# The last full group of a graph layer: its first tile in a bank of its own, and the short group's message sum moved ahead of its layer one

## The chip, the cores and the metric

One core of one Trainium2 chip runs the kernel. The metric is device time in microseconds (us) of one execution. All times are in us unless marked ns. Engines are named as the profile names them: PE is TensorE (PEld its weight loads), DVE is VectorE, ACT is ScalarE, POOL is GpSimd, SP is SyncE.

## The reference

There are 50000 nodes and 25000 edges of 128 features each; the edges are sorted by target node.

```python
msg = relu(x[src] + edge_attr)
agg = segment_sum(msg, dst, num_segments=50000)
h = x + agg
h = relu(relu(h @ W1 + b1) @ W2 + b2)      # W1 is 128 x 256, W2 is 256 x 128
out = layernorm(x + h)                      # over the 128 features of a node
```

## The kernel before

The nodes are cut into 131 groups. Groups 0 to 129 have 384 nodes, in three tiles of 128. Group 130 has the last 80 nodes, in one tile. The code calls group 130 `LAST` and group 129 `END`. Every engine has one program, written out by hand in program order, and engines meet only at semaphores. What an engine does next is therefore fixed by its own list, even where a later entry could already run.

A group g passes through these steps, given with the function and the line at which the trace records it:

- DVE adds edge attributes to gathered source rows (`add_edge_attr`, L609). ACT takes the relu, rounded, as the high part (`high_part`, L765). DVE forms the rest as the low part (`low_part`, L616) and a 0/1 matrix from the targets (`select`, L582 to L592).
- PE transposes x into a PSUM bank (`turn_x`, L859) and adds the messages by matmuls with the high and low parts (`sum_messages`, L886). The bank is `hT_ps` for all groups but 1, 2 and 3, which have banks of their own (`bank_of`). ACT copies the bank to SBUF (`copy_hT`, L771).
- PE does layer one in two halves (`hidden_sum`, L922). ACT adds the bias and takes the relu, one instruction for each half (`hidden`, L777). PE does layer two (`output_sum`, L930): for each half h a matmul for each tile into `h2_ps[g % 2]`, with one signal, `h2_summed`, after the last matmul of the second half.
- DVE adds the bias (`add_bias`, L632), then relu and x (`add_x`, L646), then takes the statistics, one instruction for each tile (`statistics`, L653), and merges them (`aggregate`, L662). ACT takes the square root (`deviation`, L782), DVE the reciprocal (L668) and the shift (L673). The scaled rows y come from ACT (`normalize`, L796) and POOL (L549, and L573 for the last groups), or for group 130 from DVE (`normal_tile`, L680), and SP stores them.

PE's list for a group g is `hidden_sum(g)`, `turn_x(g+1)`, `sum_messages(g+1)`, `output_sum(g)` for both halves. So the sum of group 130 stands between layer one and layer two of group 129. Its matmuls wait for `msg_lo_ready` of group 130.

DVE's list around the end is: for group 128 `add_bias(128)`, `low_part(130)`, `add_x(128)`, statistics and merge of 128; then, for group 129, reciprocal and shift of groups 127 and 128, `add_bias(129)`, `add_x(129)`, statistics and merge of 129; then `add_bias(130)`, reciprocal and shift of 129, and the rest of group 130.

ACT's list for group 129 is: both halves of `hidden(129)`, `deviation(127)`, `copy_hT(130)`, the first tile of y of group 126, `deviation(128)`, the second tile of y of 126; then both halves of `hidden(130)`, two tiles of y of 128, `deviation(129)`.

Of the kernel before, what the change touches and what calls it, by code (L numbers as in the profile page):

```python
# [7 lines left out]
ALU = mybir.AluOpType  # L8
# [7 lines left out]
T = 3  # L16
# [23 lines left out]
EB, XB, ZB, YB, SB = 6, 6, 8, 6, 8  # L40
# [10 lines left out]
def partitions(g, c):  # L51
    return LP if g == c["LAST"] else 128


def tiles(g, c):
    return LT if g == c["LAST"] else T
# [380 lines left out]
def main_path(nc, x, pairs, edge_attr, out, c, sb, sem, checks):  # L437

    D = x.shape[1]
    GROUPS, LAST, HC = c["GROUPS"], c["LAST"], c["HC"]  # L440
    ident, eps_col, b2_sb, node_in_range = c["ident"], c["eps_col"], c["b2_sb"], c["node_in_range"]
    w1_sb, b1_sb, w2_sb = c["w1_sb"], c["b1_sb"], c["w2_sb"]
    src_of, dst_of = c["src_of"], c["dst_of"]
    hT_ps, h1T_ps, h2_ps = c["hT_ps"], c["h1T_ps"], c["h2_ps"]
    R, END = c["R"], LAST - 1
    src_ps = c["prep_ps"][0][:, 0:K * R].rearrange("p (k r) -> p k r", k=K)
    dst_ps = c["spare_ps"][:, 0:K * R].rearrange("p (k r) -> p k r", k=K)

    bank_of = {1: c["prep_ps"][1], 2: c["spare_ps"], 3: c["prep_ps"][0]}

    def sum_bank(g):

        return bank_of[g].rearrange("p (t n) -> p t n", t=BANK_TILES) if g in bank_of else hT_ps

    x_sb, pre_msg, x_loaded, ea_loaded = c["x_sb"], c["pre_msg"], c["x_loaded"], c["ea_loaded"]

    x_src, sel, end_sel, last_sel = c["x_src"], c["sel"], c["end_sel"], c["last_sel"]
# [4 lines left out]
    h1T = sb("h1T", [128, HC, T, 128])  # L462
    h2 = sb("h2", [128, 2, T, D])
    z = sb("z", [128, ZB, T, D])
    y = sb("y", [128, YB, T, D])
    stats = sb("stats", [128, SB, T, 6])
# [15 lines left out]
    h2_summed = sem("h2_summed")  # L482
    h2_ready = sem("h2_ready")
    z_ready = sem("z_ready")
    stats_ready = sem("stats_ready")
# [11 lines left out]
    def inside(g):  # L497

        return 0 <= g < GROUPS
# [77 lines left out]
    def main_vector(dve):  # L577
# [41 lines left out]
        def whole_part(g):  # L619
# [3 lines left out]
            nc.vector.tensor_scalar(msg_whole[:, WHOLE[g], :], pre_msg[:, g % EB, ks.start, :], 0.0, None,  # L623
                                    ALU.max).then_inc(msg_lo_ready, 1)

        def add_bias(g):

            p, n = partitions(g, c), tiles(g, c)
            if g == 0:
                dve.wait_ge(c["b2_loaded"], 16)  # L630
            dve.wait_ge(h2_summed, g + 1)
            nc.vector.tensor_tensor(h2[0:p, g % 2, 0:n, :], h2_ps[g % 2][0:p, 0:n, :], b2_sb[0:p, :, :].to_broadcast([p, n, D]),  # L632
                                    ALU.add).then_inc(h2_ready, 1)

        def z_free(g):

            if g >= ZB:
                dve.wait_ge(y_ready, g - ZB + 1)
                if g - ZB >= POOL_FROM:
                    dve.wait_ge(y_tile_ready, g - ZB - POOL_FROM + 1)  # L640

        def add_x(g):

            p, n = partitions(g, c), tiles(g, c)
            dve.wait_ge(h2_ready, g + 1)
            nc.vector.scalar_tensor_tensor(z[0:p, g % ZB, 0:n, :], h2[0:p, g % 2, 0:n, :], 0.0, x_sb[0:p, g % XB, 0:n, :],  # L646
                                           ALU.max, ALU.add).then_inc(z_ready, 1)

        def statistics(g):
            p = partitions(g, c)  # L650
            dve.wait_ge(z_ready, g + 1)
            for t in range(tiles(g, c)):
                last = nc.vector.bn_stats(stats[0:p, g % SB, t, :], z[0:p, g % ZB, t, :])  # L653
            last.then_inc(stats_ready, 1)
# [10 lines left out]
        def reciprocal(g):  # L665
            p, n = partitions(g, c), tiles(g, c)
            dve.wait_ge(std_ready, g + 1)
            nc.vector.reciprocal(rstd[0:p, g % SB, 0:n], std[0:p, g % SB, 0:n]).then_inc(rstd_ready, 1)  # L668

        def shifts(g):  # L670
            p, n = partitions(g, c), tiles(g, c)
            dve.wait_ge(rstd_ready, g + 1)
            nc.vector.scalar_tensor_tensor(shift[0:p, g % SB, 0:n], mean_var[0:p, g % SB, 0:n, 0], -1.0, rstd[0:p, g % SB, 0:n],  # L673
                                           ALU.mult, ALU.mult).then_inc(shift_ready, 1)
# [44 lines left out]
        for g in range(2, LAST):  # L719
            if g == END:  # L720
                for done in (g - 2, g - 1):
                    reciprocal(done)
                    shifts(done)
            add_bias(g)
            if inside(g + 2):
                low_part(g + 2)
            add_x(g)
            if inside(g - 2) and g < END:
                reciprocal(g - 2)
            statistics(g)  # L730
            if inside(g - 2) and g < END:
                shifts(g - 2)
            z_free(g + 1)
            if inside(g + 3):
                select(g + 3)
            aggregate(g)
            if inside(g + 3):
                add_edge_attr(g + 3)
            if g in TARGETS_FOUND:
                checks["find_targets"](dve, TARGETS_FOUND.index(g))  # L740
            if g == TARGETS_CHECKED:
                checks["check_targets"](dve)
            if g == CHECKED + 1:
                checks["set_general"](dve)
# [106 lines left out]
    def main_tensor(pe):  # L851
        def turn_x(g):

            p = partitions(g, c)
            pe.wait_ge(x_loaded[g % XB], (g // XB + 1) * 16)
            for t in range(tiles(g, c)):
                if t == 1 and g not in bank_of:
                    pe.wait_ge(sel_ready, g - 1)
                nc.tensor.matmul(sum_bank(g)[:, t, 0:p], x_sb[0:p, g % XB, t, :], ident[0:p, 0:p], is_transpose=True,  # L859
                                 start=(t == 0), stop=False, skip_group_check=True)  # L860

        def sum_messages(g, only=None):

            n = tiles(g, c)
            if g in bank_of:
                pe.wait_ge(sel_ready, g - 1)
            for i, ks in enumerate(parts(g, c)):
                if only not in (None, i):
                    continue
                pe.wait_ge(msg_lo_ready, parts_to(g, c) + i + 1)  # L870
                for k in range(ks.start, ks.stop):
                    if g == LAST:
                        p0, p1, tile = 0, LP, last_sel[:, :]
                    elif g == END:
                        p0, p1 = (0, WP) if k == 0 else (END_LO, END_LO + END_WP)
                        tile = end_sel[:, k, :]
                    else:
                        p0, p1, tile = LO[k], LO[k] + WP, sel[:, g % EB, k, :]
                    cols = tile.rearrange("p (t q) -> p t q", t=n)[:, :, 0:p1 - p0]
                    final = i == len(parts(g, c)) - 1 and k == ks.stop - 1  # L880
                    if g in WHOLE and i == 1:
                        last = nc.tensor.matmul(sum_bank(g)[:, 0:n, p0:p1], msg_whole[:, WHOLE[g], :], cols.bitcast(FP32),  # L882
                                                start=False, stop=final, skip_group_check=True)
                        continue
                    for part in (msg_hi, msg_lo):
                        last = nc.tensor.matmul(sum_bank(g)[:, 0:n, p0:p1], part[:, g % EB, k, :], cols,  # L886
                                                start=False, stop=final, skip_group_check=True)
            if only in (None, len(parts(g, c)) - 1):
                last.then_inc(hT_summed, 1)
# [26 lines left out]
        def hidden_sum(g):  # L916
            p, n = partitions(g, c), tiles(g, c)
            pe.wait_ge(hT_copied, g + 1)
            for h in range(HC):
                if h == 1 and inside(g - 2):  # L920
                    pe.wait_ge(h2_ready, g - 1)
                nc.tensor.matmul(h1T_ps[h][:, 0:n, 0:p], w1_sb[:, h * 128:(h + 1) * 128], hT[:, 0:n, 0:p],  # L922
                                 start=True, stop=True).then_inc(h1_summed, 1)

        def output_sum(g, h):

            p = partitions(g, c)
            pe.wait_ge(h1_ready, g * HC + h + 1)
            for t in range(tiles(g, c)):
                last = nc.tensor.matmul(h2_ps[g % 2][0:p, t, :], h1T[:, h, t, 0:p], w2_sb[:, h, :],  # L930
                                        start=(h == 0 and t == 0), stop=(h == HC - 1), skip_group_check=True)
            if h == HC - 1:
                last.then_inc(h2_summed, 1)

# [13 lines left out]
        for g in (1, 2):  # L948
# [8 lines left out]
            sum_messages(g + 1)  # L957
            output_sum(g, 1)
        for g in range(3, GROUPS):
            hidden_sum(g)  # L960
            if inside(g + 1):
                turn_x(g + 1)
                sum_messages(g + 1)
            if g == CHECKED:
                checks["sum_flags"](pe)
            for h in range(HC):
                output_sum(g, h)
# [379 lines left out]
```

## Time and profile before

| | |
|---|---|
| median of three runs | 475.73 us (475.53 to 476.36) |
| the profiled execution's own time | 475.52 us |
| its span, first to last instruction | 473.8 us |
| around the span | 1.72 us |
| PE busy | 458.1 us, 97% of the span |
| DVE, ACT, POOL busy | 92%, 84%, 77% |
| mean granted clock of PE | 0.988 |

A row of the timeline gives the start, the time it covers, the engine, the line, the operation with output and input, the number of instructions merged into the row, and in brackets the idle time of that engine before it and what ended it. Matmuls overlap each other, so a row of several matmuls is longer than what it adds to the chain; the chain of work shows what each piece adds.

### The profile page before, as it was taken

Reading aid. Unit: us, or ns where it says so; the run is one execution under the profiler, and the core shown is the slowest. Engines: PE = TensorE matmul, PEld = TensorE weight load, DVE = VectorE, ACT = ScalarE, POOL = GpSimd, SP = SyncE. Lnnn points to the kernel's source line nnn. Section 1 sums busy time; section 2 is a strip of 40 time slices with the busy share of each in tenths; the row PEclk is TensorE's granted clock in tenths of the full one; section 3 lists DMA queues with packets and bytes.
Section 4 is the critical chain, followed back from the end, with each engine's and each line's share of the span. In section 5 each row is a group of like instructions: output and inputs, shape, how many; then the busy total and the mean of one; then the engine's idle time right before and its main releaser. Section 6 shows DMA issues by size and latency. Waiting matters only on the chain.

```text
span 473.8 us, 10533 instructions
## 1 busy us (share of the span) xinstructions
PE 458.1 (97%) x3033; PEld 378.9 (80%) x3033; DVE 434.8 (92%) x1761; ACT 395.7 (84%) x924; POOL 366.5 (77%) x403
## 2 busy tenths in 40 slices
PE   7779999999999999999999999999999999999994
PEld 5658888888788888888888888888888888888883
DVE  5649999999999999999999999999999999999996
ACT  2339888889888888888988888888989888888885
POOL 6536888888877777787888888888888888888843
PEclk9979999999999999999999999999999999999998
DMA  5626666666667666766666666666666666666632
GB/s 126 183 57 174 201 189 200 191 197 191 198 175 208 183 199 191 200 188 190 199 193 198 191 200 191 199 191 198 188 198 186 206 182 201 187 200 188 194 113 86
DMA packets 83613, 86.80 MB, mean 183 GB/s; under 512 B 11767, under 2 KB 79252, under 8 KB 83556
## 3 DMA queue, kind: packets, MB, share of 16 engines
q1 hardware_dynamic: 74388, 68.76, 46.2%
q0 software_dynamic: 8496, 17.38, 14.1%
q8 instruction: 23, 0.38, 0.4%
q14 instruction: 34, 0.28, 0.2%
q10 hardware_dynamic: 672, 0.00, 0.1%
HBM read 60.51 MB, written 25.60 MB: 182 GB/s over the span
## 4 chain that ended last, share of the span: by engine, by line
PE 95%; another core or an unknown queue 1%; DVE 1%; ACT 1%; DMA 1%; issue 0%; ACTq 0%; DVEq 0%
PE h_ps L930 37%; PE h1T_ps L922 36%; PE hT_ps L886 12%; PE hT_ps L859 9%; DMA dst_next<-in_dst_dram 1%; PE h1T_ps L413 0%; ACT h1T L777 0%; PE prep_ps L423 0%; ACT hT L771 0%; DVE stats L653 0%; ACT std L782 0%; DVE z L646 0%; PE prep_ps L882 0%; PE prep_ps L912 0%
## 5 line engine op out<-in xcount | busy, mean ns | idle before, releaser
L115 POOL DMA_INDIRECT x_src<-in_x_dram,src_of x256 | 269.9, 1054 | 84.5 <-issue 58.1
L930 PE MATMUL h_ps<-w_sb,h1T 128*128 128x128 f32 x1564 | 198.4, 276 | 0.8 <-issue 0.5
L922 PE MATMUL h1T_ps<-hT,w_sb 128*128 128x384 f32 (+1 forms) x524 | 191.6, 488 | 4.9 <-ACT hT L771 4.9
L777 ACT ACTIVATE h1T<-h1T_ps,b_sb 128x384 f32<-128x384 f32 (+1 forms) x262 | 151.8, 580 | 49.5 <-issue 32.9
L930 PEld LDWEIGHTS h_ps<-w_sb,h1T 128*128 128x128 f32 x1564 | 186.4, 193 | 1.2 <-issue 0.7
L922 PEld LDWEIGHTS h1T_ps<-hT,w_sb 128*128 128x128 f32 x524 | 89.9, 192 | 40.3 <-ACT hT L771 4.8
L796 ACT ACTIVATE y<-z,shift,rstd 128x128 f32<-128x128 f32 x261 | 113.6, 482 | 0.6 <-DVE shift L673 0.5
L632 DVE TENSOR_TENSOR h<-h_ps,b_sb 128x384 f32<-128x384 f32 x131 | 72.7, 555 | 26.3 <-PE h_ps L930 15.2
L549 POOL TENSOR_SCALAR y<-z,rstd,shift 128x128 f32<-128x128 f32 x123 | 85.4, 694 | 13.5 <-DVE shift L673 9.1
L653 DVE BATCH_NORM_STATS2 stats<-z 128x6 f32<-128x128 f32 x391 | 88.7, 282 | 0.1
L859 PEld LDWEIGHTS hT_ps<-ident,x_sb 128*128 128x128 f32 (+1 forms) x379 | 49.5, 142 | 39.6 <-issue 22.8
L592 DVE TENSOR_TENSOR sel<-node_in_range,dst_of 128x432 fp32r<-128x432 f32 x127 | 76.2, 600 | 0.0
L646 DVE SCALAR_TENSOR_TENSOR z<-h,x_sb 128x384 f32<-128x384 f32 x131 | 72.2, 551 | 0.0
L886 PE MATMUL hT_ps<-sel,msg_hi 128*128 128x216 f32 x250 | 71.2, 310 | 0.0
L771 ACT ACTIVATE hT<-hT_ps 128x384 f32<-128x384 f32 x128 | 62.6, 489 | 1.5 <-PE hT_ps L900 1.4
L886 PE MATMUL hT_ps<-sel,msg_lo 128*128 128x216 f32 x250 | 62.3, 276 | 0.0
L859 PE MATMUL hT_ps<-ident,x_sb 128*128 128x128 f32 (+1 forms) x379 | 62.1, 272 | 0.0
L765 ACT ACTIVATE msg_hi<-pre_msg 128x256 fp32r<-128x256 f32 (+1 forms) x132 | 54.3, 412 | 8.4 <-DVE pre_msg L609 4.5
L616 DVE SCALAR_TENSOR_TENSOR msg_lo<-pre_msg,msg_hi 128x256 fp32r<-128x256 f32 (+1 forms) x132 | 54.2, 410 | 4.3 <-ACT msg_hi L765 4.0
L609 DVE TENSOR_TENSOR pre_msg<-pre_msg,x_src 128x256 f32<-128x256 f32 (+1 forms) x135 | 57.7, 428 | 0.0
L886 PEld LDWEIGHTS hT_ps<-sel,msg_lo 128*128 128x128 f32 x250 | 48.0, 192 | 0.0
L886 PEld LDWEIGHTS hT_ps<-sel,msg_hi 128*128 128x128 f32 x250 | 47.8, 191 | 0.0
(133 smaller groups left out, 183.8 us busy)
## 6 DMA issues: line engine op xcount, KB each, us to landing
x_sb<-in_x_dram SPq DMA_DIRECT2D x130, 192.0 KB
out_dram<-y SPq DMA_DIRECT2D x130, 192.0 KB
pre_msg<-in_edge_attr_dram SPq DMA_DIRECT2D x130, 128.0 KB
x_src<-in_x_dram,src_of POOLq DMA_INDIRECT x256
w_sb<-in_w_dram SPq DMA_DIRECT2D x2, 128.0 KB
dst_rows<-in_dst_dram SPq DMA_DIRECT2D x1, 97.7 KB
x_src<-in_x_dram,first_pairs POOLq DMA_INDIRECT x4, 2.8
b_sb<-in_b_dram SPq DMA_DIRECT2D x1, 64.0 KB, 3.0
```

Of the source, the lines that this page charges most:

```text
L115: nc.gpsimd.indirect_dma_start(out=c["x_src"][:, g % EB, k, :], out_offset=None, in_=x, in_offset=bass.IndirectOffsetOnAxis(ap=index, axis ...
L549: nc.gpsimd.tensor_scalar(y[:, g % YB, 2, :], z[:, g % ZB, 2, :], rstd[:, g % SB, 2:3], shift[:, g % SB, 2:3], ALU.mult, ALU.add).then_inc ...
L592: nc.vector.tensor_tensor(sel[:, g % EB, :, :], node_in_range[:, :, :].to_broadcast([128, K, T * WP]), dst_of[:, g - FIRST_ROW:g - FIRST_R ...
L632: nc.vector.tensor_tensor(h2[0:p, g % 2, 0:n, :], h2_ps[g % 2][0:p, 0:n, :], b2_sb[0:p, :, :].to_broadcast([p, n, D]), ALU.add).then_inc(h ...
L646: nc.vector.scalar_tensor_tensor(z[0:p, g % ZB, 0:n, :], h2[0:p, g % 2, 0:n, :], 0.0, x_sb[0:p, g % XB, 0:n, :], ALU.max, ALU.add).then_in ...
L653: last = nc.vector.bn_stats(stats[0:p, g % SB, t, :], z[0:p, g % ZB, t, :])
L777: nc.scalar.activation(h1T[:, h, 0:n, 0:p], h1T_ps[h][:, 0:n, 0:p], ACT.Relu, bias=b1_sb[:, h:h + 1]).then_inc(h1_ready, 1)
L796: return nc.scalar.activation(y[0:p, g % YB, t, :], z[0:p, g % ZB, t, :], ACT.Identity, bias=shift[0:p, g % SB, t:t + 1], scale=rstd[0:p, ...
L859: nc.tensor.matmul(sum_bank(g)[:, t, 0:p], x_sb[0:p, g % XB, t, :], ident[0:p, 0:p], is_transpose=True, start=(t == 0), stop=False, skip_g ...
L886: last = nc.tensor.matmul(sum_bank(g)[:, 0:n, p0:p1], part[:, g % EB, k, :], cols, start=False, stop=final, skip_group_check=True)
L922: nc.tensor.matmul(h1T_ps[h][:, 0:n, 0:p], w1_sb[:, h * 128:(h + 1) * 128], hT[:, 0:n, 0:p], start=True, stop=True).then_inc(h1_summed, 1)
L930: last = nc.tensor.matmul(h2_ps[g % 2][0:p, t, :], h1T[:, h, t, 0:p], w2_sb[:, h, :], start=(h == 0 and t == 0), stop=(h == HC - 1), skip_ ...
```

## The change

The short group gets a PSUM bank of its own for its sum (`spare_ps`, used before only in the preparation and by group 2), and PE's list for group 129 is now `turn_x(130)`, `sum_messages(130)`, `hidden_sum(129)`, `output_sum(129)`. The first tile of layer two of group 129 goes to another bank (`end_ps`, in `prep_ps[1]`), with a signal of its own after its second half. DVE takes group 129 in two parts, tile 0 and then tiles 1 and 2, each through bias, x and statistics; then one merge. The counts of `h2_summed`, `h2_ready` and `z_ready` for group 130 go up by one.

```diff
-    bank_of = {1: c["prep_ps"][1], 2: c["spare_ps"], 3: c["prep_ps"][0]}
+    bank_of = {1: c["prep_ps"][1], 2: c["spare_ps"], 3: c["prep_ps"][0], LAST: c["spare_ps"]}
+    end_ps = c["prep_ps"][1][:, 0:D]
...
+        def end_parts():
+
+            for i, ts in enumerate((slice(0, 1), slice(1, T))):
+                dve.wait_ge(h2_summed, END + 1 + i)
+                nc.vector.tensor_tensor(h2[:, END % 2, ts, :], h2_ps[END % 2][:, ts, :] if i else end_ps.rearrange("p (t n) -> p t n", t=1),
+                                        b2_sb[:, :, :].to_broadcast([128, ts.stop - ts.start, D]), ALU.add).then_inc(h2_ready, 1)
+                dve.wait_ge(h2_ready, END + 1 + i)
+                nc.vector.scalar_tensor_tensor(z[:, END % ZB, ts, :], h2[:, END % 2, ts, :], 0.0, x_sb[:, END % XB, ts, :],
+                                               ALU.max, ALU.add).then_inc(z_ready, 1)
+                dve.wait_ge(z_ready, END + 1 + i)
+                for t in range(ts.start, ts.stop):
+                    last = nc.vector.bn_stats(stats[:, END % SB, t, :], z[:, END % ZB, t, :])
+            last.then_inc(stats_ready, 1)
...
                 for done in (g - 2, g - 1):
                     reciprocal(done)
                     shifts(done)
+                end_parts()
+                aggregate(g)
+                continue
             add_bias(g)
...
-                last = nc.tensor.matmul(h2_ps[g % 2][0:p, t, :], h1T[:, h, t, 0:p], w2_sb[:, h, :],
-                                        start=(h == 0 and t == 0), stop=(h == HC - 1), skip_group_check=True)
+                alone = g == END and t == 0
+                tile = end_ps if alone else h2_ps[g % 2][0:p, t, :]
+                last = nc.tensor.matmul(tile, h1T[:, h, t, 0:p], w2_sb[:, h, :],
+                                        start=(h == 0 and (t == 0 or (g == END and t == 1))), stop=(h == HC - 1), skip_group_check=True)
+                if alone and h == HC - 1:
+                    last.then_inc(h2_summed, 1)
...
         for g in range(3, GROUPS):
+            if g == END:
+                turn_x(LAST)
+                sum_messages(LAST)
             hidden_sum(g)
-            if inside(g + 1):
+            if g < END:
                 turn_x(g + 1)
                 sum_messages(g + 1)
```

## Rows read from the trace of the kernel before

**Rows 1.** The page's chain that ended last: its shares of the span by engine.

```profile
PE 95%; another core or an unknown queue 1%; DVE 1%; ACT 1%; DMA 1%; issue 0%; ACTq 0%; DVEq 0%
```

**Rows 2.** The same chain in order of time, end: start, us added, what (count).

```profile
462.94 1.31 PE h1T_ps L922 x4
...
464.26 0.58 ACT h1T L777
464.85 0.18 ACT std L782
...
465.16 0.38 ACT y L796
465.54 0.19 ACT std L782
...
465.75 0.19 DVE rstd L668
...
465.97 0.21 DVE shift L673
```

**Rows 3.** Timeline, weight loads and matmuls of groups 129 and 130, and their ACT.

```profile
462.66 0.95 PEld L922 LDWEIGHTS h1T_ps<-hT,w_sb 128*128 128x128 f32 x4
...
463.62 1.23 ACT L777 ACTIVATE h1T<-h1T_ps,b_sb 128x384 f32<-128x384 f32 x2 [0.53 <-PE h1T_ps L922]
...
464.07 0.19 PEld L886 LDWEIGHTS hT_ps<-last_sel,msg_hi 128*128 128x128 f32 x1 [0.18 <-issue]
...
464.29 1.42 PEld L930 LDWEIGHTS h_ps<-w_sb,h1T 128*128 128x128 f32 x12
464.32 1.58 PE L930 MATMUL h_ps<-w_sb,h1T 128*128 128x128 f32 x12
...
466.56 0.66 PE L930 MATMUL h_ps<-w_sb,h1T 128*80 128x128 f32 x4 [0.26 <-ACT h1T L777]
```

**Rows 4.** Timeline, DVE from the bias of group 128 to the last y.

```profile
462.97 0.56 DVE L632 TENSOR_TENSOR h<-h_ps,b_sb 128x384 f32<-128x384 f32 x1 [0.59 <-PE h_ps L930]
463.45 0.28 DVE L616 SCALAR_TENSOR_TENSOR msg_lo<-pre_msg,msg_hi 128x128 fp32r<-128x128 f32 x1
...
466.10 0.55 DVE L632 TENSOR_TENSOR h<-h_ps,b_sb 128x384 f32<-128x384 f32 x1
466.68 0.76 DVE L646 SCALAR_TENSOR_TENSOR z<-h,x_sb 128x384 f32<-128x384 f32 x1
467.47 0.68 DVE L653 BATCH_NORM_STATS2 stats<-z 128x6 f32<-128x128 f32 x3
468.29 0.32 DVE L662 BATCH_NORM_AGGREGATE mean_var<-stats 128x2 f32<-128x6 f32 x3
468.52 0.25 DVE L632 TENSOR_TENSOR h<-h_ps,b_sb 80x128 f32<-80x128 f32 x1
...
469.26 0.28 DVE L646 SCALAR_TENSOR_TENSOR z<-h,x_sb 80x128 f32<-80x128 f32 x1
469.57 0.29 DVE L653 BATCH_NORM_STATS2 stats<-z 80x6 f32<-80x128 f32 x1
...
470.82 0.34 DVE L680 TENSOR_SCALAR y<-z,rstd,shift 80x128 f32<-80x128 f32 x1
```

**Rows 5.** Groups of instructions, forms apart: count | busy us, mean ns | idle before.

```profile
L632 DVE TENSOR_TENSOR h<-h_ps,b_sb 128x384 f32<-128x384 f32 x130 | 72.5, 557 | 26.3 <-PE h_ps L930 15.2 <-remote 5.1 <-issue 2.7
L646 DVE SCALAR_TENSOR_TENSOR z<-h,x_sb 128x384 f32<-128x384 f32 x130 | 71.9, 553 | 0.0
```

**Rows 6.** Timeline, POOL: the y of groups 127 and 128.

```profile
465.72 2.04 POOL L573 TENSOR_SCALAR y<-z,rstd,shift 128x128 f32<-128x128 f32 x4 [0.19 <-DVE shift L673]
```

**Rows 7.** Timeline, PE after an idle of 1.14 us and after one of 4.60 us.

```profile
5.39 1.68 PE L423 MATMUL prep_ps<-dst_rows_f,row_holds 125*128 125x201 f32 x4 [1.14 <-DVE row_holds L366]
...
26.52 2.93 PE L922 MATMUL h1T_ps<-hT,w_sb 128*128 128x384 f32 x4 [4.60 <-ACT hT L771]
```

**Rows 8.** Stretches: us, busy (instructions) of PE, PEld, DVE, ACT, POOL, clock, DMA.

```profile
5.00:6.00 1.00, 0.61 (x2) 0.64 (x3) 0.75 (x3) 0.20 (x1) 0.39 (x1) 1.00 0.35 83
...
26.00:28.00 2.00, 1.48 (x3) 0.87 (x4) 0.56 (x1) 0.47 (x1) 0.96 (x2) 0.50 0.00 0
```

More of the change, by code:

```diff
@@ L630, in add_bias @@
                 dve.wait_ge(c["b2_loaded"], 16)
-            dve.wait_ge(h2_summed, g + 1)
+            dve.wait_ge(h2_summed, g + 1 + (g == LAST))
             nc.vector.tensor_tensor(h2[0:p, g % 2, 0:n, :], h2_ps[g % 2][0:p, 0:n, :], b2_sb[0:p, :, :].to_broadcast([p, n, D]),
@@ L644, in add_x @@
             p, n = partitions(g, c), tiles(g, c)
-            dve.wait_ge(h2_ready, g + 1)
+            dve.wait_ge(h2_ready, g + 1 + (g == LAST))
             nc.vector.scalar_tensor_tensor(z[0:p, g % ZB, 0:n, :], h2[0:p, g % 2, 0:n, :], 0.0, x_sb[0:p, g % XB, 0:n, :],
@@ L650, in statistics @@
             p = partitions(g, c)
-            dve.wait_ge(z_ready, g + 1)
+            dve.wait_ge(z_ready, g + 1 + (g == LAST))
             for t in range(tiles(g, c)):
```

## The prediction

> **What bounds the kernel now.** I read the page's chain first: 95% of the span is TensorE work that follows on TensorE work [rows 1]. For almost all of the span a microsecond of TensorE is a microsecond of time. The change touches only the end, so the second view is the same chain in order of time, from layer one of group 129 on [rows 2]. The reader is to see where TensorE leaves the chain. It leaves at 464.24, when layer one of group 129 ends (462.94 + 1.31). From there the end is set by ScalarE and VectorE: the second half of hidden(129), the deviation of 127, the copy of group 130's sum, one tile of y and the deviation of 128, with nothing idle between, until VectorE gets the reciprocal of 128 at 465.75. Its shift ends at 466.18. The third view is the timeline of VectorE [rows 4], where its bias of group 129 starts at 466.10, in the shadow of that shift. Layer two of group 129 had ended at 465.90 (464.32 + 1.58) [rows 3]. So VectorE took group 129 late because of its own list, 0.20 after TensorE was done. From there VectorE and ScalarE hand on to each other until the last y ends at 471.16. Two readings follow. Whatever delays layer one of group 129 delays the end one for one, as ScalarE's list behind it has no gap. And an earlier signal for the first tile of group 129 finds VectorE busy.
>
> **The move of the sum.** On TensorE the same three small matmuls (one transpose, two sums) stand in another place; no DMA is issued by them, and no step on the queues of SP or POOL is moved. The new bank costs nothing: nothing has written or read it since group 2. The dropped wait for a free z buffer is for a group eight before and long met. What costs is a wait that the old place had hidden. The two sum matmuls need the low part of group 130. On VectorE that instruction stands behind the bias of group 128, and this one waits for layer two of group 128: it starts at 462.97 after 0.59 of idle that TensorE ended, and the low part follows from 463.45 to 463.73 [rows 4]. In the old place the sum's weights were loaded at 464.07, 0.34 after that, so the wait was free; layer one of 129 covered it. In the new place TensorE finishes layer two of 128 at 462.94 [rows 2], transposes the 80 rows, and then stands until 463.73, with everything left on its list behind that wait: layer one and two of 129 and all of 130. ScalarE waits for it with hidden(129) and all that is behind it in its list, VectorE with the reciprocals of 127 and 128, POOL with the y of 127 and 128.
>
> When does layer one start then? Release to first weight load is 0.02 to 0.05 in the chain's own hand-overs (464.24 to 464.26 for one [rows 2]); I take 0.03. From the first weight load of the sum to that of the work behind it is 0.22 (464.07 to 464.29 [rows 3]). So the weights of layer one are loaded at 463.73 + 0.03 + 0.22 = 463.98 instead of 462.66 [rows 3]: **1.32 later**. From below: if the two sums drain as fast as the chain shows four bigger ones, about 0.1 less, 1.2. From above: a first ScalarE half that starts 0.1 later behind a TensorE that had stood, 1.45. I take 1.32 because it comes from the same three matmuls.
>
> Layer two of 129 loses the filler between it and layer one, but it starts only when the first half of hidden(129) is there. That half began 0.96 after layer one's first weights (462.66 to 463.62) and takes 0.58 [rows 2, 3]: 463.98 + 0.96 + 0.58 = 465.52, then 1.58, so it ends near 467.1, with tile 0 some 0.5 earlier (four of the twelve matmuls come after it). VectorE ends the shift of 128 at 466.18 + 1.32 = 467.50 and would begin the first part at about 467.42. Both parts are ready by then, as before.
>
> **The split on VectorE.** It adds one bias and one add of x; statistics stay three. One-tile forms take 0.25, 0.28 and 0.29 [rows 4], three-tile forms 0.557 and 0.553 [rows 5]; in a line between them two tiles take 0.405 and 0.417. So the bias takes 0.25 + 0.405 instead of 0.557, 0.10 more, and x 0.28 + 0.417 instead of 0.553, 0.14 more. Start to start, with 0.03 from a result to the next that needs it: bias 0.28, x 0.31, statistics about 0.21 until the next bias, which waits for nothing; then 0.435, 0.447 and 0.49 + 0.14 for two statistics and the wait before the merge. That is 2.31 from first bias to merge. Now it is 2.19 (466.10 to 468.29 [rows 4]), with an x of 0.76 in it, 0.21 over the mean of 0.553 [rows 5]; POOL's four tiles of y run beside it, 465.72 to 467.76 [rows 6]. As these move by about the same 1.3, both smaller adds of x fall beside them again; at 0.76 / 0.553 that is 0.11 and 0.16 more. So 2.31 to 2.58 against 2.19: 0.12 to 0.39 later. I take **0.30**, nearer the upper end, as POOL's run would cover the first add whole and the second for most of its length. The merge, group 130 and the store follow as now: group 130's layer two ended at 467.22 [rows 3], 1.30 ahead of its bias at 468.52 [rows 4], and moves by no more than that bias does.
>
> A page speaks against the split. The Trainium skill, "Perfetto Trace Analysis", section Optimizing Scalar/DVE Operations, gives each VectorE instruction a fixed overhead of about 60 ns on SBUF and 125 ns on PSUM and advises larger operations on a full engine. By its figures the two added instructions would cost an estimated 0.19 in place of 0.24 and the sum would fall by 0.05; the rows above are used.
>
> **Sum.** 1.32 + 0.30 = 1.62 on the profiled execution's 475.52: 477.14. That execution is 0.21 under the median of the runs shown, 475.73, on which it would be 477.35. I put 477.2. From the bounds: 1.2 + 0.12 = 1.3 gives 476.8, 1.45 + 0.39 = 1.84 gives 477.6 on the median.
>
> **Rivals.** *The parts start early* (not slower). VectorE reaches the first part before tile 0 is summed, so that one tile is done while TensorE still works on the other two. It decides if the shift of 128 ends before about 466.6, 0.9 ahead of what I work out. Then the merge comes some 0.2 earlier than with one part, and if POOL's run is over or not yet begun the 0.21 on x goes too: 1.2 - 0.2 - 0.2 = 0.8, so 476.3 to 476.5, no difference that can be told. For it: TensorE is delayed at its source. Against: ScalarE's list puts the deviations of 127 and 128 behind the same delayed layer one [rows 2]. The Trainium skill, same page and section, has this rule: breaking up instructions may let work complete sooner where VectorE holds others up without being saturated. Chance 0.13.
>
> *The wait is not paid.* Only the three matmuls' own time stands ahead of layer one, some 0.4 from transpose to the second sum, plus the split: 0.4 + 0.3, 476.2 to 476.4. It needs a low part that is ready by 463.1. Against: the bias of 128 cannot start before TensorE's result, and the low part follows it in the list [rows 4]. Chance 0.06.
>
> *The clock falls.* TensorE's new idle of some 0.6 could halve its granted clock. After an idle of 4.60 the clock stood at 0.50, which is 1.2 GHz, and layer one took 2.93 [rows 7, 8]. Then layer two of 129 would end about 3.3 later than now, and with the split 478.8 to 479.0. Against: after an idle of 1.14 the clock stood at 1.00, which is 2.4 GHz [rows 7, 8]. Chance 0.06.
>
> *The start moves.* Engines stand for about 5 us near 22, where VectorE's bias waits 5.1 for something that the profile does not name [rows 5], and a changed program could shift that either way by a microsecond or more. Nothing before group 129 is changed. Chance 0.05, half each way.
>
> **How the numbers follow.** Forecast 0.70. What can be told from no change is 0.2%, 0.95 us: 474.8 to 476.7. Slower by more: the forecast, less 0.02 for its lower edge, with the clock and half of the moved start: 0.76. Within: the first two rivals and that edge: 0.21. Faster: 0.03. The range, 475.9 to 478.4, takes in the forecast with its bounds, the first two rivals and the spread of the runs (0.8); it leaves out the clock and most of the moved start.
>
> **What would show it.** Right: TensorE idle for some 0.5 ahead of the first sum matmul of group 130, ended by VectorE's low part; first weights of layer one of 129 near 463.98; the reciprocal of 128 near 467.1, still released by ScalarE; both parts back to back with no wait for TensorE; the first merge of 129 near 469.9; last y near 472.4 to 472.8. Wrong: no such idle, or a first part that waits for TensorE, or a clock under 1.00 between 464 and 467.

## The result, and the profile after

| | before | changed |
|---|---|---|
| median of 19 runs each, us | 475.53 (474.42 to 476.36) | 477.01 (476.07 to 477.99) |
| ratio, 95% interval | | 1.0034 [1.0026, 1.0042] |
| profiled execution, us | 475.52 | 476.25 |
| its span, us | 473.8 | 474.5 |
| mean granted clock of PE | 0.988 | 0.992 |

The changed kernel is slower by 1.48 us, or 0.34%, and the interval of the ratio lies clear of 1. 477.2 was forecast.

The span grew by 0.7 only. The profiled execution of the changed kernel happened to reach group 128 earlier: its layer one begins at 458.57, and at 459.33 in the kernel before. No entry in the engines' lists ahead of that point was changed, and the last section shows that this start wanders from execution to execution. So the traces are compared from there on. The yardstick is the time from the first matmul of layer one of group 128 to the end of the last y: 471.16 - 459.33 = 11.83 before, 471.89 - 458.57 = 13.32 now, **1.49 more**. That agrees with the 1.48 of the medians.

The chain of the changed kernel, in order of time, with start, us added, engine, tile and line (the counterpart of [rows 2]):

```profile
462.21 0.56 DVE h L647
462.77 0.21 DVE msg_lo L617
462.98 0.14 issue
463.12 0.39 PE spare_ps L904 x2
463.50 1.38 PE h1T_ps L940 x4
464.88 0.02 issue
464.91 0.58 ACT h1T L795
...
466.39 0.19 DVE rstd L683
...
466.79 0.21 DVE h L631
...
468.49 0.50 DVE stats L638 x2
468.99 0.02 issue
469.01 0.33 DVE mean_var L677 x3
...
471.55 0.34 DVE y L695
```

In the kernel before, TensorE held this end of the chain until layer one of group 129 had ended [rows 2]. Now the chain goes over VectorE in the middle of it: the bias of group 128, the low part of group 130, a release of 0.14, the two sum matmuls, and only then layer one of 129. The timeline of the same stretch, with the idle time of an engine and what ended it in brackets (the counterpart of [rows 3, 4, 6]):

```profile
458.57 1.46 PE L940 MATMUL h1T_ps<-hT,w_sb 128*128 128x384 f32 x4
...
462.69 0.28 DVE L617 SCALAR_TENSOR_TENSOR msg_lo<-pre_msg,msg_hi 128x128 fp32r<-128x128 f32 x1
...
463.08 0.19 PEld L904 LDWEIGHTS spare_ps<-last_sel,msg_hi 128*128 128x128 f32 x1 [1.04 <-issue]
463.12 0.28 PE L904 MATMUL spare_ps<-last_sel,msg_hi 128*128 128x80 f32 x1 [0.87 <-DVE msg_lo L617]
...
463.30 0.95 PEld L940 LDWEIGHTS h1T_ps<-hT,w_sb 128*128 128x128 f32 x4
...
466.18 1.84 POOL L574 TENSOR_SCALAR y<-z,rstd,shift 128x128 f32<-128x128 f32 x4 [1.41 <-DVE shift L688]
...
466.71 0.28 DVE L631 TENSOR_TENSOR h<-prep_ps,b_sb 128x128 f32<-128x128 f32 x1
...
467.02 0.32 DVE L634 SCALAR_TENSOR_TENSOR z<-h,x_sb 128x128 f32<-128x128 f32 x1
...
468.03 0.43 DVE L634 SCALAR_TENSOR_TENSOR z<-h,x_sb 128x256 f32<-128x256 f32 x1
```

TensorE stands 0.87 us until the low part ends it. The first weights of layer one of 129 come 4.73 after the start of the yardstick, and came at 3.33 before. The stretches of the changed kernel (us, busy time and count of PE, PEld, DVE, ACT and POOL, granted clock, DMA) show that the idle did not touch the clock:

```profile
462.50:463.00 0.50, 0.00 (x0) 0.00 (x0) 0.50 (x3) 0.00 (x0) 0.00 (x0) 1.00 0.02 9
463.00:463.50 0.50, 0.38 (x3) 0.41 (x4) 0.50 (x3) 0.00 (x0) 0.00 (x0) 1.00 0.94 350
...
464.00:465.00 1.00, 0.97 (x4) 0.30 (x2) 0.53 (x5) 0.67 (x2) 0.45 (x1) 1.00 0.00 0
...
466.00:467.00 1.00, 0.91 (x9) 0.75 (x7) 0.64 (x4) 0.96 (x4) 0.82 (x2) 1.00 0.00 0
```

### The profile page after: what moved, and what is told of

It reads as the page before. It is cut to its first block, busy times and chain, and to the rows that moved or that the text cites. A ratio compares the mean times of both kernels' runs of the same rounds, so it can differ in the third digit from the quotient of the medians.

```text
span 474.5 us, 10535 instructions
## 1 busy us (share of the span) xinstructions
PE 457.8 (96%) x3033; PEld 377.9 (80%) x3033; DVE 434.7 (92%) x1763; ACT 395.2 (83%) x924; POOL 365.0 (77%) x403
## 4 chain that ended last, share of the span: by engine, by line
PE 95%; another core or an unknown queue 1%; DVE 1%; ACT 1%; DMA 1%; issue 0%; ACTq 0%; DVEq 0%
PE h_ps L950 36%; PE h1T_ps L940 36%; PE hT_ps L904 12%; PE hT_ps L877 9%; DMA dst_next<-in_dst_dram 1%; PE h1T_ps L413 1%; PE prep_ps L423 0%; ACT h1T L795 0%; ACT hT L789 0%; ACT std L800 0%; DVE stats L638 0%; DVE z L634 0%; PE prep_ps L930 0%; PE prep_ps L926 0%
## 5 line engine op out<-in xcount | busy, mean ns | idle before, releaser
L647 DVE TENSOR_TENSOR h<-h_ps,b_sb 128x384 f32<-128x384 f32 (+1 forms) x130 | 72.1, 555 | 25.4 <-PE h_ps L950 14.1
L877 PEld LDWEIGHTS hT_ps<-ident,x_sb 128*128 128x128 f32 x378 | 49.4, 142 | 39.4 <-issue 22.7
L661 DVE SCALAR_TENSOR_TENSOR z<-h,x_sb 128x384 f32<-128x384 f32 (+1 forms) x130 | 71.5, 550 | 0.0
L877 PE MATMUL hT_ps<-ident,x_sb 128*128 128x128 f32 x378 | 61.9, 273 | 0.0
```

## The experiments

The positions below are counted from the first matmul of layer one of group 128 of the same trace; the last column is the yardstick. "Times" is the ratio to the kernel before on the same chip, and a time "over before" in the text on a run is worked out from that ratio.

| kernel | first weights of layer one of 129 | first bias of 129 | first merge of 129 | end of last y | times, 95% interval |
|---|---|---|---|---|---|
| before | 3.33 | 6.77 | 8.96 | 11.83 | |
| changed | 4.73 | 8.14 | 10.44 | 13.32 | 1.0034 [1.0026, 1.0042] |
| changed, again | 4.74 | 8.15 | 10.46 | 13.33 | 1.0025 [1.0014, 1.0035] |
| move alone | 4.73 | 8.14 | 10.16 | 13.03 | 1.0030 [1.0017, 1.0043] |
| split alone | 3.33 | 6.76 | 9.07 | 11.94 | 1.0003 [0.9994, 1.0013] |
| early low part | 4.06 | 7.46 | 9.73 | 12.61 | 1.0033 [1.0021, 1.0045] |
| early low part, again | 4.05 | 7.46 | 9.77 | 12.65 | 1.0012 [1.0003, 1.0021] |
| fed sum | 3.67 | 7.08 | 9.36 | 12.23 | 1.0011 [0.9998, 1.0024] |
| early parts | 3.33 | 6.20 | 8.65 | 11.60 | 0.9990 [0.9973, 1.0006] |
| early parts, again | 3.33 | 6.20 | 8.48 | 11.43 | 0.9996 [0.9985, 1.0007] |

The move alone, the split alone and the first runs of the early low part and of the early parts were measured beside each other (median of before 476.65); the changed kernel again, the fed sum and the two second runs beside each other later, on another chip (475.44). All kernels with the split also leave out VectorE's wait for a free z buffer of group 130; the move alone keeps it.

**The move alone.** The split is left out of the changed kernel.

```diff
-    bank_of = {1: c["prep_ps"][1], 2: c["spare_ps"], 3: c["prep_ps"][0]}
+    bank_of = {1: c["prep_ps"][1], 2: c["spare_ps"], 3: c["prep_ps"][0], LAST: c["spare_ps"]}
...
+            if g == END:
+                turn_x(LAST)
+                sum_messages(LAST)
             hidden_sum(g)
-            if inside(g + 1):
+            if g < END:
```

> The sum of group 130 stands ahead of layer one of group 129, in its bank of its own; the split of group 129 is left out. Yardstick in the trace: from the first matmul of layer one of group 128 to the end of the last y; it is 11.83 us in the kernel before (459.33 to 471.16) and 13.32 in the changed one (458.57 to 471.89). Theory (TensorE waits for VectorE's low part of group 130, which is queued behind the bias of group 128): TensorE idle for about 0.9 ahead of the first sum matmul, layer one of 129 some 1.4 later than before, yardstick 13.1 to 13.3, time 1.3 to 1.5 us over before. Rival (the two added VectorE instructions are the cost): yardstick 11.9, time within 0.2 us of before.

Its timeline:

```profile
460.68 1.46 PE L922 MATMUL h1T_ps<-hT,w_sb 128*128 128x384 f32 x4
...
465.22 0.28 PE L886 MATMUL spare_ps<-last_sel,msg_hi 128*128 128x80 f32 x1 [0.87 <-DVE msg_lo L616]
...
465.41 0.95 PEld L922 LDWEIGHTS h1T_ps<-hT,w_sb 128*128 128x128 f32 x4
...
468.28 2.03 POOL L573 TENSOR_SCALAR y<-z,rstd,shift 128x128 f32<-128x128 f32 x4 [1.41 <-DVE shift L673]
...
469.40 0.59 DVE L646 SCALAR_TENSOR_TENSOR z<-h,x_sb 128x384 f32<-128x384 f32 x1
```

The wait is there to the hundredth, and so is the place of layer one. The time is 1.4 us over before (0.30% of 476.65). The yardstick, 13.03, is 0.07 under what was expected: the add of x took 0.59 here, with POOL beside it for all its length, where it took 0.76 in the same company in the kernel before [rows 4, 6]. The move is the cost of the change.

**The split alone.** TensorE's order and the bank of group 130 are as before, all else as in the changed kernel.

```diff
+    end_ps = c["prep_ps"][1][:, 0:D]
...
+                end_parts()
+                aggregate(g)
+                continue
...
```

> Group 129 in two parts on VectorE with the bank and the signal for tile 0; TensorE's order and the bank of group 130 as in the kernel before. Theory: both parts stand behind the shift of group 128 and are fed by then, so the parts run back to back, first bias to merge takes 2.3 instead of 2.19, yardstick 11.9 to 12.2 (before 11.83), time 0.1 to 0.3 us over before, which is not clear of no change. Rival (the split is the cost of the change): yardstick 13.2, time 1.3 us over. Rival (the early tile helps by itself): yardstick 11.6, time 0.2 under.

Its timeline:

```profile
460.16 1.46 PE L940 MATMUL h1T_ps<-hT,w_sb 128*128 128x384 f32 x4
...
465.90 0.39 PE L950 MATMUL prep_ps<-w_sb,h1T 128*128 128x128 f32 x2
...
466.80 0.20 DVE L688 SCALAR_TENSOR_TENSOR shift<-mean_var,rstd 128x3 f32<-128x3 f32 x1
466.92 0.28 DVE L631 TENSOR_TENSOR h<-prep_ps,b_sb 128x128 f32<-128x128 f32 x1
```

Tile 0 is summed at 466.29 (465.90 + 0.39), and VectorE takes it at 466.92, right behind the shift of group 128. The early signal buys nothing. By the trace the split costs 0.11, and the times show no difference that can be told from none.

**The early low part.** The changed kernel; the high part of 130 stands ahead of two tiles of y on ScalarE, and the low part ahead of the bias of 128 on VectorE.

```diff
+            if g + 2 == LAST:
+                low_part(LAST)
             add_bias(g)
-            if inside(g + 2):
+            if inside(g + 2) and g + 2 < LAST:
                 low_part(g + 2)
...
             if inside(g + 1):
                 copy_hT(g + 1)
+            if g + 2 == LAST:
+                high_part(LAST)
...
```

> The changed kernel, but the low part of group 130 no longer stands behind the bias of group 128: ScalarE takes the high part of 130 right after its copy of 129, ahead of the two tiles of y of 125, and VectorE takes the low part of 130 ahead of the bias of 128. Theory (the queued low part is the cost): the low part ends before TensorE ends layer two of 128, TensorE waits less than 0.2 ahead of the sum, layer one of 129 is about 0.4 later than in the kernel before (the time of the three matmuls), yardstick 12.2 to 12.5, time 0.4 to 0.7 us over before and 0.8 to 1.1 under the changed kernel. Rival (the loss is in the order of the matmuls itself, whatever the low part does): yardstick 13.2 to 13.4, as in the changed kernel.

Its timeline:

```profile
461.20 1.46 PE L944 MATMUL h1T_ps<-hT,w_sb 128*128 128x384 f32 x4
...
464.29 0.31 ACT L785 ACTIVATE msg_hi<-pre_msg 128x128 fp32r<-128x128 f32 x1 [0.29 <-DVE pre_msg L610]
...
464.63 0.29 DVE L617 SCALAR_TENSOR_TENSOR msg_lo<-pre_msg,msg_hi 128x128 fp32r<-128x128 f32 x1 [0.38 <-ACT msg_hi L785]
...
465.07 0.28 PE L908 MATMUL spare_ps<-last_sel,msg_hi 128*128 128x80 f32 x1 [0.19 <-DVE msg_lo L617]
```

TensorE's wait falls from 0.87 to 0.19 and the yardstick by 0.71, to 12.61, where 12.2 to 12.5 was expected; layer one of 129 is 0.73 later than in the kernel before, and not about 0.4. The high part itself now waited 0.29 for VectorE to add the edge attributes. And the time was 1.6 us over before, twice what the end of the trace shows. The trace reaches layer one of 128 only at 461.20. So two things were run next: the same kernel again, and one in which that last wait is gone too.

**The early low part again.**

> The kernel with the early low part again: its trace gave a yardstick 0.78 us over before, its six times gave 1.4 to 1.6 over. Theory (the difference lies ahead of the change, in the first 35 us, where every engine stands once for some microseconds and TensorE's granted clock is at half for a while, and varies from run to run): yardstick 12.6 again, time 0.5 to 1.1 us over before. Rival (something after group 128 that the yardstick misses): time 1.4 or more over before again, with the start of layer one of 128 where the kernel before has it.

Its timeline, start and end of the yardstick:

```profile
459.25 1.46 PE L944 MATMUL h1T_ps<-hT,w_sb 128*128 128x384 f32 x4
...
471.56 0.34 DVE L695 TENSOR_SCALAR y<-z,rstd,shift 80x128 f32<-80x128 f32 x1
```

The yardstick is 12.65 again, the time now 0.6 us over before (0.12% of 475.44), and layer one of 128 begins at 459.25, 1.95 earlier than in its first trace. Part of that can lie between the two sets, as the medians of the kernel before are 1.21 apart. But in its own set, too, the first trace is late: the other three begin layer one of 128 at 460.16 to 460.74, 0.46 to 1.04 ahead of its 461.20. So the excess of the first measurement lay ahead of the change, as far as one trace can stand for its times. It was not all in the first 35 us, as the theory had it; the last section has the rest.

**The fed sum.** The kernel with the early low part, and the edge attributes of 130 added one step earlier.

```diff
+            if g + 3 == LAST:
+                edge_attr_there(LAST)
+                add_edge_attr(LAST)
             if inside(g + 3):
                 select(g + 3)
             aggregate(g)
-            if inside(g + 3):
+            if inside(g + 3) and g + 3 < LAST:
                 add_edge_attr(g + 3)
```

> As the kernel with the early low part, and the edge attributes of group 130 are added one step earlier on VectorE (ahead of the selection matrix of 130 and the merge of 127), as ScalarE's high part waited 0.29 us for them. First weights of layer one of 129, counted from the first matmul of layer one of 128, came at 3.33 us in the kernel before, 4.06 with the early low part and 4.73 in the changed kernel. Theory (the wait costs, and beside it only the time of the three matmuls): no wait ahead of the sum, first weights at 3.6 to 3.75, yardstick 12.1 to 12.4, time 0.3 to 0.6 us over before. Rival (the order costs more than the matmuls' own time): first weights at 4.0 or later, yardstick 12.6 or more.

Its timeline:

```profile
458.51 1.46 PE L947 MATMUL h1T_ps<-hT,w_sb 128*128 128x384 f32 x4
...
461.54 0.29 DVE L617 SCALAR_TENSOR_TENSOR msg_lo<-pre_msg,msg_hi 128x128 fp32r<-128x128 f32 x1
461.85 0.14 PEld L884 LDWEIGHTS spare_ps<-ident,x_sb 80*128 80x128 f32 x1
461.96 0.23 PE L884 MATMUL spare_ps<-ident,x_sb 80*128 80x80 f32 x1
461.96 0.19 PEld L911 LDWEIGHTS spare_ps<-last_sel,msg_hi 128*128 128x128 f32 x1
...
462.18 0.95 PEld L947 LDWEIGHTS h1T_ps<-hT,w_sb 128*128 128x128 f32 x4
```

The low part ends at 461.83, before TensorE wants it, and no wait is left. Layer one of 129 is still 0.34 later than in the kernel before (3.67 against 3.33): the time of the three matmuls, which were free in their old place. The yardstick is 0.40 over before, 0.31 of it at the first bias and 0.09 from the split. The times can't confirm it: 0.5 us over before by the ratio, none by the medians (475.41 and 475.44), and the interval holds 1.

**The changed kernel again**, beside these.

> The changed kernel itself, beside the next three on one chip, so that they can be set against it. Yardstick (first matmul of layer one of group 128 to the end of the last y) 13.3 us as in its first trace, time 1.2 to 1.8 us over before.

The yardstick repeats to 0.01 (13.33), and the wait ahead of the sum is 0.87 again. The time is 1.2 us over before (0.25% of 475.44).

**The early parts.** The kernel with the split alone; VectorE is free when tile 0 comes.

```diff
-                for done in (g - 2, g - 1):
-                    reciprocal(done)
-                    shifts(done)
+                reciprocal(g - 2)
+                shifts(g - 2)
                 end_parts()
                 aggregate(g)
+                reciprocal(g - 1)
+                shifts(g - 1)
                 continue
...
+            if g == END:
+                deviation(g - 2)
             for h in range(HC):
                 hidden(g, h)
-            if inside(g - 2):
+            if inside(g - 2) and g < END:
                 deviation(g - 2)
...
+        deviation(END)
         y_free(LAST - 2)
         normalize(LAST - 2, 0)
         normalize(LAST - 2, 1).then_inc(y_act_ready, 1)
-        deviation(END)
         y_free(END)
```

> As the kernel with the split alone, but VectorE is free when tile 0 comes: ScalarE takes the deviation of 127 ahead of hidden(129) and the deviation of 129 ahead of the two tiles of y of 128, and VectorE takes reciprocal and shift of 128 after the merge of 129. Theory (the early signal was worth nothing because VectorE was busy until the shift of 128): the first part now starts about 0.5 earlier, while TensorE still works on layer two of 129, the merge of 129 comes 0.3 to 0.5 earlier than in the kernel before, yardstick 11.4 to 11.6, time 0.2 to 0.4 us under before. Rival (the parts wait for TensorE or for ScalarE anyway): yardstick 11.8 to 12.1, time as before.

> The kernel with the early parts again, for a narrower interval. Its first trace gave a yardstick of 11.60 against 11.83 before. Theory (the end is 0.23 us shorter): yardstick 11.6, time 0.1 to 0.4 us under before, a ratio of 0.9992 to 0.9998, which may not be told from 1. Rival (a gain at the end is given back by the stores): yardstick 11.6 and time as before or over it.

The timeline of the second of the two:

```profile
459.37 1.46 PE L943 MATMUL h1T_ps<-hT,w_sb 128*128 128x384 f32 x4
...
465.33 0.61 PE L953 MATMUL h_ps<-w_sb,h1T 128*128 128x128 f32 x4
...
465.57 0.28 DVE L631 TENSOR_TENSOR h<-prep_ps,b_sb 128x128 f32<-128x128 f32 x1
...
467.85 0.31 DVE L677 BATCH_NORM_AGGREGATE mean_var<-stats 128x2 f32<-128x6 f32 x3
...
470.46 0.34 DVE L695 TENSOR_SCALAR y<-z,rstd,shift 80x128 f32<-80x128 f32 x1
```

The first bias of 129 starts at 465.57, while TensorE works on the other tiles until 465.94, and 0.57 earlier than before, counted from the start of the yardstick. The end gains 0.23 in one trace and 0.40 in the other; the second add of x took 0.60 in the first and 0.42 in the second. This kernel has new lists as well as the finer signal: with reciprocal and shift of 128 out of the way, a bias of all three tiles could have started too when TensorE ended, at 6.57 after the start of the yardstick, where it stood at 6.77 before. What the finer signal is worth by itself would take a run with these lists and without the split, and there is none. Both intervals of the times hold 1, so a gain of this kernel isn't shown by the times; it is read from the traces alone.

## Why the prediction was right

**TensorE leaves the chain at layer one of 129, and what delays that delays the end one for one.** Shown in four sizes. First weights later by 0.34, 0.73, 1.40 and 1.40 (fed sum, early low part, changed, move alone) put the first bias later by 0.31, 0.69, 1.37 and 1.37, always 0.03 or 0.04 less.

**The move costs a wait on the low part, 1.32.** Right; it measured 1.40, within the bounds of 1.2 and 1.45. The rest is the release: I took 0.03 from the low part's end to the first weights, and it was 0.11 (462.97 to 463.08). The row that I took it from, 464.24 to 464.26 [rows 2], is a hand-over from TensorE to ScalarE and not to a weight load. The wait and the matmuls are told apart by the fed sum: 0.34 is the matmuls' own time, 1.06 the wait. TensorE's idle is 0.87, where I had put 0.5 in one place and 0.6 in another: beside the longer release, the transpose of the 80 rows ended only 0.06 after layer two's last matmul (462.24 and 462.18), most of it in that matmul's shadow.

**Both parts stand behind the shift of 128.** Right. The reciprocal of 128, at 466.39, is released by ScalarE. With the 0.76 by which this trace is ahead it stands at 467.15, where 467.1 was forecast, and the last y ends at 472.65, where 472.4 to 472.8 was. No part waited for TensorE.

**The split costs 0.30.** This term was mis-sized. First bias to merge took 2.30 (466.71 to 469.01) against 2.19 [rows 4], so 0.11, just under the lower bound of 0.12. Two steps of the term failed.

The first let POOL's tiles stretch both adds of x by 0.76 / 0.553, and 0.18 of the 0.30 stands for that. The adds took 0.32 and 0.43 (0.28 and 0.417 without POOL), 0.05 more together. The second began at 468.03, when POOL had ended at 468.02. And being beside POOL is no fixed price: the one add of three tiles took 0.76 in the kernel before and 0.59 in the move alone, both times wholly beside POOL. POOL's fourth tile of that run, before and in the move alone:

```profile
467.02 0.74 POOL L573 TENSOR_SCALAR y<-z,rstd,shift 128x128 f32<-128x128 f32 x1
```

```profile
469.57 0.74 POOL L573 TENSOR_SCALAR y<-z,rstd,shift 128x128 f32<-128x128 f32 x1
```

Both adds end 0.42 after the third tile, which ends where the fourth starts (467.44 and 467.02, 469.99 and 469.57), and the fourth takes 0.74 where the others take 0.43. The add of the kernel before began 0.34 ahead of the third tile's end, that of the move alone 0.17 ahead; that is the 0.17 between 0.76 and 0.59. So in these two traces the add's price depends on where in a tile of POOL it starts. The first add of the changed kernel started 0.01 ahead of a tile's end (467.02 and 467.03) and lost 0.04. The Trainium skill, "SBUF — State Buffer", section Who interferes with whom, says that a VectorE instruction with two SBUF inputs contends with a POOL instruction that reads SBUF, and that the order of issue decides who is held. These two traces agree with both. In the early parts POOL's tile is held instead (0.57 for the tile in which the first add starts, in both traces). Which of the two is held when they start close together stays open: adds that started 0.10 and 0.12 after a tile (kernel before, early parts) were held, and adds at 0.11 to 0.14 (early parts, both traces) were not.

The second step left 0.14 for the wait between the last statistics and the merge, as in the kernel before, and put the dropped wait for a free z buffer at nothing, as long met. The chain of the kernel before, at the merges of 129 and of 130 (DVEq is VectorE's sequencer):

```profile
468.19 0.05 DVEq L658
...
468.29 0.33 DVE mean_var L662 x3
...
469.90 0.19 DVE mean_var L662
```

In the kernel before the statistics of 129 end at 468.17, and the merge starts 0.12 later; in the move alone it is 0.12 too. In the changed kernel it is 0.02 (468.99 to 469.01). The merge of 130 in the kernel before, where the list has no such wait, starts 0.03 after its statistics (469.87). So the two parts cost 0.21 up to the end of the statistics (2.28 against 2.07), and 0.10 came back ahead of the merge. That the dropped wait is the reason is read from these rows; no run has the split with the wait left in.

So the change on VectorE has two prices, both with that 0.10 taken off: 0.11 over a kernel whose add took 0.76, and 0.29 over one whose add took 0.59 (changed against move alone, 13.32 - 13.03).

**Sum.** 1.62 forecast, 1.49 by the traces, 1.48 by the medians. The wait carries the sum and was right in kind and size. That the total came so near is helped by two misses that point opposite ways: 0.05 too little up to the first bias (1.37 against 1.32), 0.19 too much for the split.

**The rivals.** *The parts start early* did not happen, but its mechanism is real: with VectorE free, the merge comes 0.31 and 0.48 earlier, though how much of it the finer signal brings isn't shown. The Trainium skill, "Perfetto Trace Analysis", section Optimizing Scalar/DVE Operations, says that breaking up instructions may let work complete sooner where VectorE isn't saturated. The early parts are in line with that, and the changed kernel gained nothing, with VectorE busy when the tile came. *The wait is not paid* fell with the 0.87 of idle. *The clock falls* fell with a clock of 1.00 all the way from 462.5 to 467. *The start moves* has something to it, but not as an effect of the change: see the last section.

## What to carry to other kernels

Before a step is moved ahead on one engine, look up what it waits for and where the producer of that stands in the list of its own engine; a wait that was free in the old place can become the chain, and the order of the lists decides it, not the data. Small steps that lie in a hand-over between two engines can be free there and cost their full time elsewhere, here 0.34 us for three matmuls. A finer signal can pay only if its reader is idle when it comes: find what that reader does at that moment before the signal is split.

## What the runs showed of the hardware

Release from VectorE to TensorE cost 0.11 to 0.12 to the first weights and 0.14 to 0.15 to the first matmul when TensorE had stood in the wait, in the changed kernel, in the move alone and in the early low part alike; the hand-over from TensorE to ScalarE in the same chains took 0.02 to 0.05.

The start wanders more than the change weighs. The first matmul of layer one of 128, which nothing in these kernels touches, came between 458.51 (fed sum) and 461.20 (early low part, first trace), 460.16 to 461.20 in the set measured first and 458.51 to 459.40 in the later one. TensorE, VectorE and ScalarE stand for several microseconds between 18 and 28: in the kernel before once, for 4.60, 5.14 and 5.18, in the first trace of the early low part in several pieces of 1.0 to 3.9. What ended ScalarE's the profile names only as remote. After them TensorE's granted clock is at half for some time [rows 7, 8]. These stretches are of the changed kernel and of the early low part, first trace:

```profile
30.00:32.00 2.00, 2.00 (x18) 1.90 (x16) 1.97 (x10) 1.02 (x3) 0.00 (x0) 1.00 0.29 62
```

```profile
30.00:32.00 2.00, 2.00 (x9) 1.52 (x8) 1.45 (x6) 1.22 (x4) 0.39 (x1) 0.50 0.19 51
```

In the first the clock is back at 1.00 (2.4 GHz), in the second it is still at 0.50 (1.2 GHz), with half the matmuls done. By ScalarE's copy of group 8 the changed kernel is 0.76 ahead of the kernel before (48.31 and 49.07), the same 0.76 as at layer one of 128. The first trace of the early low part is 1.10 behind there (50.17). It loses another 0.76 at group 59, where ScalarE stands for 1.03 ahead of that copy, at 225.49. The move alone and the first trace of the early parts, of the same set, lose 0.77 and 0.79 there. What the engines wait for at the start, and at group 59, was not tested and stays open.
